# A gather by one-hot products: one float32 product against two rounded ones, with the splitting done on ScalarE and GpSimd

**Trace summary.** One profiled execution on the slowest core, in us unless ns is written; L12 is line 12 of the kernel. 1 busy time (PEld: TensorE's weight loads), 2 busy tenths in 40 slices (PEclk: granted clock), 3 DMA queues, 4 the chain that ended last, 5 costly groups with the idle time before them and its releaser, 6 DMA issues.

```text
span 954.7 us, 19713 instructions
## 1 busy us (share of the span) xinstructions
PE 889.0 (93%) x7768; PEld 612.1 (64%) x7768; DVE 778.8 (82%) x1183; ACT 554.8 (58%) x831; POOL 634.7 (66%) x576
## 2 busy tenths in 40 slices
PE   1688999999999799999999999999999999999997
PEld 1555778777877579655655756655656666665564
DVE  7768988998887555798798788788888888878876
ACT  3453666666664363656665755765755756656662
POOL 3357888888886041658657867856966955866872
PEclk9787999999999899999999999999999999999998
DMA  8100000000000230201201211211220110120110
GB/s 224 34 2 1 2 2 3 2 2 3 3 2 2 61 118 2 78 20 45 66 4 61 69 32 55 65 34 35 74 66 16 62 56 26 62 76 20 45 50 23
DMA packets 24964, 38.26 MB, mean 40 GB/s; under 512 B 9317, under 2 KB 15481, under 8 KB 22825
## 3 DMA queue, kind: packets, MB, share of 16 engines
q1 hardware_dynamic: 23240, 34.74, 12.0%
q10 hardware_dynamic: 1632, 2.27, 0.8%
HBM read 28.29 MB, written 1.43 MB: 31 GB/s over the span
## 4 chain that ended last, share of the span: by engine, by line
PE 57%; DVE 21%; issue 12%; POOL 6%; ACT 3%; DMA 1%; SPq 0%; POOLq 0%; DVEq 0%
PE bank L1151 11%; PE bank L1153 9%; PE bank L1152 9%; DVE hdh L953 7%; PE bank L1307 3%; PE quad L1448 3%; DVE add L962 3%; PE bank L1416 3%; PE quad L1203 3%; DVE mx L946 2%; PE quad L1194 2%; PE bank L1266 2%; POOL arena L1073 2%; PE quad L1351 2%; POOL arena L1067 2%
## 5 line engine op out<-in xcount | busy, mean ns | idle before, releaser
L946 DVE TENSOR_REDUCE mx<-quad 128x4 f32<-128x2048 f32 x64 | 146.3, 2286 | 37.5 <-PE quad L1448 37.4
L1119 POOL CAST hdh<-xn 128x512 fp32r<-128x512 f32 x96 | 66.0, 688 | 155.0 <-ACT xn L622 155.0
L639 ACT ACTIVATE ex<-quad 128x2048 f32<-128x2048 f32 x64 | 120.6, 1884 | 58.8 <-PE quad L1458 58.8
L1121 POOL TENSOR_TENSOR hdl<-hd,hdh 128x512 fp32r<-128x512 f32 x96 | 129.6, 1350 | 7.7
L1121 POOL TENSOR_TENSOR hdl<-xn,hdh 128x512 fp32r<-128x512 f32 x96 | 128.9, 1343 | 7.7
L1151 PE MATMUL bank<-hdh,W2h 128*128 128x512 f32 x256 | 114.0, 445 | 6.1 <-DVE hdl L956 4.9
L622 ACT ACTIVATE xn<-bank,b1c 128x512 f32<-128x512 f32 x128 | 87.8, 686 | 27.6 <-POOL hdl L1121 19.5
L622 ACT ACTIVATE hd<-bank,b1c 128x512 f32<-128x512 f32 x112 | 76.9, 687 | 43.9 <-PE bank L1153 27.0
L1152 PE MATMUL bank<-hdh,W2l 128*128 128x512 f32 x256 | 101.1, 395 | 0.0
L1153 PE MATMUL bank<-hdl,W2h 128*128 128x512 f32 x256 | 100.9, 394 | 0.0
L1151 PE MATMUL bank<-cH,W1h 128*128 128x512 f32 x192 | 81.0, 422 | 0.7 <-DVE cL L973 0.7
(11 more groups left out here) (301 smaller groups left out, 2197.1 us busy)
## 6 DMA issues: line engine op xcount, KB each, us to landing
cwB<-gate_rows SPq DMA_DIRECT2D x16, 1024.0 KB, 4.7
kx<-kqh SPq DMA_DIRECT2D x32, 64.0 KB, 2.1
qx<-kqh SPq DMA_DIRECT2D x32, 64.0 KB, 2.1
W1r<-in_L_ffn_W SPq DMA_DIRECT2D x1, 1024.0 KB, 10.9
kx<-kql SPq DMA_DIRECT2D x16, 64.0 KB, 2.1
qx<-kql SPq DMA_DIRECT2D x16, 64.0 KB, 2.1
rec<-rec_rows SPq DMA_DIRECT2D x32, 32.0 KB, 2.2
out<-fin SPq DMA_DIRECT2D x4, 256.0 KB, 2.3
```

The lines of the kernel that those rows point to most:

```text
L639: act.activation(ex[:, t % 2, :, :], quad[:, :, :], ACT.Exp, scale=float(AD) ** -0.5).then_inc(ROUND["exps_ready"], 1)
L946: dve.tensor_reduce(mx[:, t, :, 0], quad[:, :, :], AX_X, ALU.max, negate=True).then_inc(ROUND["score_max"], 1)
L1119: pool.tensor_copy(hdh[:, m % RING, :], tile(n)).then_inc(ROUND["pool_split"], 1)
L1121: pool.tensor_tensor(hdl[:, m % RING, :], tile(n), hdh[:, m % RING, :], ALU.subtract).then_inc(ROUND["pool_split"], 1)
```

**Starting point.**

| | us |
|---|---|
| median of 3 runs (958.56 to 959.65) | 959.31 |
| the profiled execution's own time | 956.6 |
| its span, first to last instruction | 954.7 |
| TensorE busy (share of the span) | 889.0 (93%) |
| VectorE busy | 778.8 (82%) |
| GpSimd busy | 634.7 (66%) |
| ScalarE busy | 554.8 (58%) |
| mean granted TensorE clock | 0.975 |

**Computes.**

```python
logits = jnp.einsum('bsd,de->bse', x, Wg) + bg
probs = jax.nn.softmax(logits, axis=-2)
vals, idx = jax.lax.top_k(jnp.transpose(probs, (0, 2, 1)), K)      # K = 32 tokens for each expert
tok = x[bidx, idx]                                                 # the gather
h = jax.nn.relu(jnp.einsum('bekd,edo->beko', tok, w1) + b1b)
h = jax.nn.relu(jnp.einsum('bekd,edo->beko', h, w2) + b2b)
h = jnp.einsum('bekd,edo->beko', h, w3) + b3b
outputs = jnp.zeros((B, S, O), x.dtype).at[bidx, idx].add(h * vals[..., None])
```

**Patch.** Three things change together.

- xn is split into two rounded parts. ScalarE writes xnh, the rounded copy, a batch at a time (128 x 512), as the last instruction of its blocks 16 to 19. GpSimd writes xnl = xn - xnh, four subtractions of 128 x 512, after its last block. xnl lies in the memory of xn itself, so the subtraction is in place; xnh is a new buffer.
- OH is written by VectorE in the rounded type (it holds zeros and ones). It lies where it lay, at the start of the arena.
- TensorE's gather runs eight rounded products for each batch in place of four float32 ones: for each tile of tokens xnh and then xnl against the same OH rows. It waits for the subtraction of its batch.

To have a semaphore free for tokens_split, wk_high and wq_high become one counter, kq_high.

```diff
+        with ExitStack() as shared:
+            xnl = shared.enter_context(nc.sbuf_tensor("xnl", [P, B * NT, P], F32R))
         xn = sb("xn", [P, B * NT, P])
...
+        with ExitStack() as shared:
+            OH = shared.enter_context(nc.sbuf_tensor("OH", [P, 2 * PIECE], F32R))[:, :].rearrange("p (q t k) -> p q t k", q=2, t=NT)
         arena = sb("arena", [P, 10 * PIECE])
...
-        OH = piece(0, 2 * PIECE).rearrange("p (q t k) -> p q t k", q=2, t=NT)
+        xnh = sb("xnh", [P, B * NT, P], F32R)
...
+                if 16 <= s < 16 + B:
+                    act.activation(xnh[:, (s - 16) * NT:(s - 15) * NT, :], xn[:, (s - 16) * NT:(s - 15) * NT, :], ACT.Copy).then_inc(tokens_split, 1)
...
+            pool.wait_ge(tokens_split, B)
+            for b in range(B):
+                t4 = slice(b * NT, (b + 1) * NT)
+                pool.tensor_tensor(xnl[:, t4, :], xn[:, t4, :], xnh[:, t4, :], ALU.subtract).then_inc(tokens_split, 1)
             pool.wait_ge(ROUND["w1_split"], 1)
...
                 pe.wait_ge(onehot_ready, b + 1)
-                job([((slice(0, P), slice(0, S)), xn[:, b * NT + t, :], OH[:, b % 2, t, :], t == 0, t == NT - 1) for t in range(NT)])
+                pe.wait_ge(tokens_split, B + b + 1)
+                job([((slice(0, P), slice(0, S)), part[:, b * NT + t, :], OH[:, b % 2, t, :], k == 0 and t == 0, k == 1 and t == NT - 1)
+                     for t in range(NT) for k, part in enumerate((xnh, xnl))])
```

More of the change, by code:

```diff
@@ L260, in build @@
         moe_loaded = sem("moe_loaded")
-        wg_ready, choice_logits, choice_step, choice_exp, ranks_ready, ranks_turned, ranks_taken = (sem(n) for n in (
-            "wg_ready", "choice_logits", "choice_step", "choice_exp", "ranks_ready", "ranks_turned", "ranks_taken"))
+        wg_ready, choice_logits, choice_step, choice_exp, ranks_ready, ranks_turned, ranks_taken, tokens_split = (sem(n) for n in (
+            "wg_ready", "choice_logits", "choice_step", "choice_exp", "ranks_ready", "ranks_turned", "ranks_taken", "tokens_split"))
         onehot_ready, weighted_ready, job_done, job_taken, scattered, x1_ready = (sem(n) for n in (
@@ L269, in build @@
         squares_ready, dev_ready, norm_step, norm_sums, norm_done = sem("squares_ready"), sem("dev_ready"), sem("norm_step"), sem("norm_sums"), sem("norm_done")
-        wk_high, wk_low, wu_ready, wu_high, wu_low, wq_high, wq_low, theta_scaled, theta_ready = (sem(n) for n in (
-            "wk_high", "wk_low", "wu_ready", "wu_high", "wu_low", "wq_high", "wq_low", "theta_scaled", "theta_ready"))
+        kq_high, wk_low, wu_ready, wu_high, wu_low, wq_low, theta_scaled, theta_ready = (sem(n) for n in (
+            "kq_high", "wk_low", "wu_ready", "wu_high", "wu_low", "wq_low", "theta_scaled", "theta_ready"))
         target_ready, bias_ready, bias_placed, bias_first_high, weights_centred, wog_ready = (sem(n) for n in (
@@ L440, in _ @@
             act.wait_ge(wk_loaded, 16)
-            act.activation(wkh[:, :], wk[:, :], ACT.Copy).then_inc(wk_high, 1)
+            act.activation(wkh[:, :], wk[:, :], ACT.Copy).then_inc(kq_high, 1)
             for b in range(B):
@@ L461, in _ @@
             act.wait_ge(wq_loaded, 16)
-            act.activation(wqh[:, :], wq[:, :], ACT.Copy).then_inc(wq_high, 1)
+            act.activation(wqh[:, :], wq[:, :], ACT.Copy).then_inc(kq_high, 1)
             act.wait_ge(rates_biased, 1)
@@ L1042, in _ @@
             pool.memset(gb2[:, :, :], 0.0).then_inc(zeros_ready, 1)
-            pool.wait_ge(wk_high, 1)
+            pool.wait_ge(kq_high, 1)
             pool.tensor_tensor(wkl[:, :], wk[:, :], wkh[:, :], ALU.subtract).then_inc(wk_low, 1)
@@ L1056, in _ @@
             pool.tensor_tensor(wu[:, :], wu[:, :], gamB[:, :], ALU.mult).then_inc(wu_ready, 1)
-            pool.wait_ge(wq_high, 1)
+            pool.wait_ge(kq_high, 2)
             pool.tensor_tensor(wql[:, :], wq[:, :], wqh[:, :], ALU.subtract).then_inc(wq_low, 1)
```

**Forecast.** TensorE was taken as the bound, 5.19 us a batch, VectorE close at 4.82. The gather stage's 3.22 us gain, other parts costing nothing, gave 959.31 - 3.2 = 956.1 us, range 954.9 to 959.2 us.

**Effect.** The kernel needs nearly the same time, 0.38% less.

The changed kernel takes 955.02 us (median of 5 runs, 953.12 to 955.45) where the kernel before took 959.31 us (median of 5 runs, 958.15 to 959.65): 4.29 us less by the medians. The ratio estimated from all these runs is 0.9962 with a 95% interval of 0.9950 to 0.9974, which is 3.6 us, 2.5 to 4.8 us, so the gain is uncertain by about a microsecond. The forecast was 956.1 us, 3.2 us less.

The account below looks back on a forecast made before the run.

Parts of the forecast that it names:

- the forecast's own case: Whole kernel: gather stage gains 3.2 us, median 956.1 us, own range 955.2 to 957.2 us, chance 0.61.
- The gather's length: TensorE's gather per batch: 0.43 + 7 x 0.23 = 2.04 us, 1.40 us less than 3.44.
- VectorE becomes the bound after the first batch: Gather stage: shorter gather pays in full only once; then VectorE's 4.82 us a batch is the step.
- The step of 2.41 us: VectorE's OH and WP groups: each begins 2.41 us after the one before, without a break from WP(1) to WP(3).
- The splitting and the rounded OH cost nothing: ScalarE's copies, GpSimd's subtractions, VectorE's rounded OH: no cost; at the upper end OH(2) and OH(3) cost 0.5 us.
- the price put on the copies without the idle time: ScalarE blocks 16 to 19: without the 1.05 us idle cover, four copies would cost 4 x 0.63 = 2.5 us.
- clock rivals: TensorE's clock in the gather: falls for a while, 957.6 us, chance 0.18; or stays low, 964.7 us, chance 0.07.
- Its successors all hang on it: Behind the gather: experts' first product moves from 349.80 to 346.58 us and everything after moves with it.

Follow-up runs that it names:

- second set: Later runs on one chip, the changed kernel unaltered beside the kernel before: 953.64 against 958.87 us, ratio 0.9954.
- r3: Changed kernel with a second buffer for WP, so WP waits for the transposes of batch b - 2: 951.03 us, ratio 0.9925.
- r10: Changed kernel with GpSimd's four subtractions held back until the first one-hot rows are written: 954.69 us, one run.
- r9: Changed kernel with all four of ScalarE's copies at the end of block 16: 955.27 us, one run.
- filled pair: Kernel before and changed kernel, each with five extra unread rounded products in TensorE's wait before layer two: 956.43 and 953.33 us.
- r2: Kernel before with the splitting copies, subtractions and TensorE's wait added, float32 gather kept: 957.61 us, ratio 0.9991.
- r4: Kernel before with a second WP buffer, float32 gather kept: 958.88 us, ratio 0.9999.
- r7: Changed kernel with the tokens' low part left out of the gather, four rounded products a batch instead of eight: 953.28 us, ratio 0.9946.
- r1: Changed kernel run again with no edit: 953.64 us, ratio 0.9954.
- r5: Kernel before with five extra unread rounded products in TensorE's wait before layer two: 956.43 us, ratio 0.9978.

**Why the prediction was right, and where it was not.**

The direction and the mechanism held; the sum had terms of a wrong size and missed one. The forecast's 3.2 us for the gather was too large, as D1 fell by 2.83 us, and the clock added what the forecast did not have. The two errors pull opposite ways, so it is in part luck that the median, 955.02 us, comes so near: it lies just under the 955.2 to 957.2 us of the forecast's own case, and the second set's 953.64 us lies below the whole range, 954.9 to 959.2 us.

- **The gather's length.** Foretold 2.04 us, measured 2.13 us for the first and 1.86 to 1.87 us where the gathers follow transposes without a wait (r3). The step of 0.23 us from the earlier trace rows held. The 131 ns of the Trainium skill (page TensorE: Matmul & The Clock Gate, section Back-to-back issue gap) would have made it 1.05 us (an estimate); the trace does not agree.
- **VectorE becomes the bound after the first batch.** Held: the chain shows it, the second buffer is worth 3.61 us after the change and 0.16 before, and halving the gather's products is worth 0.91 us, one gather's share.
- **The step of 2.41 us.** Mis-sized: OH follows WP by 2.41 us, but WP follows OH by 2.52 (333.95 to 336.47 us). Two such steps lie on the path, 0.22 us. With the longer first gather (0.09 us) and 2.86 instead of 2.70 us from the start of the last transposes to the experts, less 0.09 us for transposes that start 2.55 instead of 2.64 us behind the start of the last WP, the foretold 3.22 us became 2.83.
- **The splitting and the rounded OH cost nothing.** Held (0.9991, 0.9981 to 1.0002, for the splitting); four comparisons that write the rounded type take 2.49 us as before (2.48 in r10's timeline above). But the price put on the copies without the idle time, 2.5 us, was too high: 2.19 us of copies in one block cost nothing (r9). The cover is the sum of the idle times down ScalarE's queue, not the first of them.
- **The clock in the gather.** It stays at 1.00 throughout, though TensorE is busy for 3.83 us of the 5.05 us from 331.44 us on, about half of it transposes. Both clock rivals fail here. The Trainium skill, page TensorE: Matmul & The Clock Gate, section Part 4: PE-mode transpose, says that the full clock does not engage for transposes; in this mix of transposes and products the trace does not bear it out.
- **The missed term.** "Its successors all hang on it": the forecast moved everything behind the gather by the same amount, and read the clock in the gather alone. The forecast's sum of 3.2 us missed 1.1 of the median's 4.29. The filled pair, 3.10 us apart, shows that the part beyond the gather is not the change's own work: it goes when the low clock at the start of layer two goes. D2 accounts for 0.5 to 1.2 us of it; where the remainder lies is open.

Not settled is whether the changed kernel avoids that low stretch by its timing or by chance. The wait in front of it alone does not decide it, since the first stretch looked the same in both kernels (TensorE busy for 1.72 of 3.40 us). Among unfilled kernels the low stretch appears in all three profiles with the old gather (before, r2, r4), and with the new one in two (r7, r9) of six (changed, r1, r3, r7, r9, r10).

**What to carry to other kernels.**

When work on the bounding engine is cut, look first at how far the next engine is from the bound: here 5.19 against 4.82 us for a batch, so of four shortened gathers only the first paid in full, until a second buffer freed the other engine. Price a cover by all the idle time down the queue until the next step that someone else waits for. And read the granted clock at every place where the bounding engine waits, not only where the code changes.

**What the runs showed of the hardware.**

- Idle time on TensorE can cost more than work: 1.3 us of products nobody reads, put into a wait, made the kernel before 2.05 us faster, and the granted clock behind the wait was 1.00 in place of 0.50 (r5).
- VectorE instructions with two SBUF operands, broadcast ones included, take up to 1.77 us beside a GpSimd subtraction instead of 0.68 us (r10), and the subtraction itself grows from 1.25 to 1.69 us (a quarter of 4.98 and of 6.75). The Trainium skill, page SBUF — State Buffer, section SBUF: two separate sides, says that the two share a port pair that one holds for a whole instruction while the other waits. The trace agrees: while the subtractions run, instructions of the two engines start by turns, each engine's 1.67 to 1.68 us apart, and 0.68 + 1.25 = 1.93 us is not exceeded.
